# Attention stage: where VectorE masks the diagonal block of the next head group

## The diff under test

The mask is no longer multiplied in when the loop reaches the own block. At the end of head group hg, between the copy of the context and the wait for the denominators' broadcast, VectorE masks the own block of group hg + 1: block n + 1 for the groups of slot 0, block n + 2 for the others, n being the last block of group hg. Before, only the groups of slot 0 were masked there. The mask itself and its wait for the exp are as they were, and so is everything on the other engines.

```diff
@@ attn_dve
         self.dve_mask(v, 0, 0)
         for k, g, b, first, last, n, hg in self.blocks():
-            if k and b == k:
-                self.dve_mask(v, n, hg)
             if last:
                 v.wait_ge(s["pv"], n + 1)
...
                 v.tensor_copy(out=sb["ctx_sb"][:], in_=self.ctx_bank).then_inc(s["ctx_cp"], 1)
-                if hg < 3:
-                    self.dve_mask(v, n + 1, hg + 1)
+                if hg + 1 < 32:
+                    self.dve_mask(v, n + 1 if hg + 1 < 4 else n + 2, hg + 1)
                 v.wait_ge(s["den_bc"], hg + 1)
                 v.reciprocal(sb["rc_sb"][:], self.bc_bank).then_inc(s["den_rc"], 1)
```

## The program it belongs to

```python
scores = jnp.einsum('bhtd,bhsd->bhts', q, k) + _alibi(t)[None]
scores = scores / math.sqrt(DQ)
scores = 30.0 * jnp.tanh(scores / 30.0)
scores = jnp.where(causal[None, None], scores, -jnp.inf)
probs = jax.nn.softmax(scores, axis=-1)
ctx = jnp.einsum('bhts,bhsd->bhtd', probs, v)
```

## The kernel as it stood

| | before |
|---|---|
| time, median of 3 runs | 2763.12 us (2763.1 to 2766.03) |
| profiled execution: time, span of the slowest core | 2764.76 us, 2762.9 us |
| TensorE matmul, busy over the span | 2420.0 us (88%) |
| VectorE, busy | 1758.0 us (64%) |
| ScalarE, busy | 1571.1 us (57%) |
| 700 to 800 us: TensorE, VectorE, ScalarE busy, granted clock | 64.84, 61.57, 69.98 us, 0.84 |
| 900 to 1000 us: the same | 67.87, 62.51, 75.41 us, 0.86 |

### Its profile

The page is one execution under the profiler, slowest core; times in us unless marked ns, Lnnn a source line. Parts: engine busy times, 40 slices in busy tenths (PEclk is TensorE's granted clock), DMA queues, the critical chain, the costliest instruction groups (busy, mean ns, idle before and its releaser), DMA issues.

```text
span 2762.9 us, 39173 instructions; the slowest of 8 cores (2753.4 to 2762.9 us)
## 1 busy us (share of the span) xinstructions
PE 2420.0 (88%) x13508; PEld 1057.5 (38%) x13508; DVE 1758.0 (64%) x2238; ACT 1571.1 (57%) x1264; POOL 368.3 (13%) x438
## 2 busy tenths in 40 slices
PE   1999997656666666799899999999999999999999
PEld 1555442111221222244244444444444444444444
DVE  3777355666666666234877777777777777656564
ACT  2555213356667777844266666666666666646462
POOL 0000000000000000000322322222223222000000
PEclk9999997687888888999899999999999999999999
DMA  7443344222332332177244444444444446555550
GB/s 176 150 150 138 67 73 72 39 42 51 54 61 46 60 65 51 17 165 194 44 72 70 69 69 70 69 70 69 69 70 70 70 71 118 123 107 123 107 115 31
DMA packets 63120, 231.21 MB, mean 84 GB/s; under 512 B 7760, under 2 KB 8144, under 8 KB 58832
## 3 DMA queue, kind: packets, MB, share of 16 engines
q0 software_dynamic: 42624, 155.21, 34.0%
q1 hardware_dynamic: 20304, 73.50, 7.6%
HBM read 367.09 MB, written 16.78 MB: 139 GB/s over the span
## 4 chain that ended last, share of the span: by engine, by line
PE 73%; DVE 10%; issue 8%; ACT 6%; DMA 2%; SPq 1%; DVEq 0%; POOL 0%; ACTq 0%; POOLq 0%
PE pq L1195 23%; PE pq L1259 16%; PE pf4t L1195 6%; PE pq L436 4%; PE pq L568 4%; PE pq L869 4%; DVE rc_sb L757 4%; ACT p4b L735 4%; PE pq L630 3%; DVE part L790 3%; PE pf4t L458 2%; PE pf5t L458 2%; ACT u L724 2%; PE pf7t L1085 2%; PE pf7t L709 2%
## 5 line engine op out<-in xcount | busy, mean ns | idle before, releaser
L1195 PE MATMUL pq<-ln2x,slots 128*128 128x512 bf16 x1968 | 526.6, 383 | 10.9 <-DVE ln2x L984 10.8
L724 ACT ACTIVATE u<-pq 128x2048 f32<-128x2048 f32 (+1 forms) x144 | 249.9, 1735 | 232.1 <-PE pq L635 171.9
L1195 PE MATMUL pq<-ln2x,slotsb 128*128 128x512 bf16 x1280 | 338.7, 379 | 0.0
L1259 PE MATMUL pq<-hn,slots 128*128 128x512 bf16 x1472 | 319.7, 379 | 0.0
L1070 ACT ACTIVATE ab<-slots 128x2048 bf16<-128x2048 bf16 x122 | 232.3, 1904 | 133.7 <-DVE slots L1154 79.5
L1151 DVE TENSOR_TENSOR ab<-ab,sc 128x2048 bf16<-128x2048 bf16 x192 | 278.3, 1449 | 20.7 <-DVE ab L1149 0.9
L1195 PEld LDWEIGHTS pq<-ln2x,slots 128*128 128x128 bf16 x1968 | 189.7, 98 | 231.7 <-issue 28.6
L1318 ACT ACTIVATE sqb<-hn 128x512 bf16<-128x512 bf16 x128 | 80.6, 629 | 319.0 <-DVE hn L1338 224.9
L1149 DVE TENSOR_TENSOR ab<-ab,th 128x2048 bf16<-128x2048 bf16 x192 | 237.5, 1237 | 26.2 <-DVE th L1127 25.9
L735 ACT ACTIVATE p4b<-u 128x2048 bf16<-128x2048 f32 (+1 forms) x144 | 253.3, 1760 | 0.0
L1072 ACT ACTIVATE slots<-slots 128x2048 bf16<-128x2048 bf16 x122 | 233.1, 1910 | 11.7 <-ACT ab L1070 0.7
(11 more groups left out here) (140 smaller groups left out, 3281.0 us busy)
## 6 DMA issues: line engine op xcount, KB each, us to landing
slots<-w POOLq DMA_DIRECT2D x122, 512.0 KB, 5.1
slotsb<-w POOLq DMA_DIRECT2D x70, 512.0 KB, 5.2
xt<-x_all SPq DMA_DIRECT2D x32, 1024.0 KB, 6.0
aw<-w POOLq DMA_DIRECT2D x64, 512.0 KB, 6.2
wqh<-wq POOLq DMA_DIRECT2D x16, 512.0 KB, 6.3
xt_own<-xt_own SPq DMA_DIRECT2D x16, 512.0 KB, 7.5
x1s<-x SPq DMA_DIRECT2D x16, 512.0 KB, 6.9
x1l<-x1s SPq DMA_DIRECT2D x16, 512.0 KB, 6.4
```

The source lines that it names most:

```text
L724: a.activation(out=sb[f"u4{n % 2}"][:, 0:1280 if own[n] else 2048], in_=src, func=AF.Tanh, scale=CS).then_inc(s["tanh"], 1)
L1195: mm = pe.matmul(self.f1_out(m, tc), self.slot(m)[:, dc * 128:(dc + 1) * 128], self.half("ln2x", dc, tc), start=(dc == 0), stop=(dc == 15))
L1259: mm = pe.matmul(self.f2_bank[2 * (d % 2) + tc], w[:, k * 128:(k + 1) * 128], hn[:, hc * OWN + tc * 512:hc * OWN + tc * 512 + 512], start= ...
```

## Timing with the edit

Run time went down by 4.6%.

The changed kernel took 2636.44 and 2637.42 us, against 2763.10 us and more before: a ratio of 0.954, 95% interval 0.9512 to 0.9568. In the profiled execution six of the eight cores took 2607 to 2614 us; the time was set by cores 6 and 7.

The account below looks back on a forecast made before the run. It took ScalarE's tanh and exp to bound attention, starved while TensorE waits for VectorE's mask. Gains of 95 and 50 us, 145 together, less 7, gave 2625 us, range 2598 to 2655.

Parts of the forecast that it names:

- The place of the mask: In attention, the mask would run at about 706.15 to 706.8, inside VectorE's 1.92 us wait for the broadcast, leaving the reciprocal in place.
- The feared opposite: Own block's exp lands after the broadcast; mask delays reciprocal some 1 us in 28 groups, copies late: 2775 us; slower 0.02.
- The sum: Attention gain over the head groups: 95 us plus 50 us, 145 us together, less 7 us for late copies.
- the long groups: 16 groups of five to eight blocks: ScalarE has no other sizeable gap, so each gives 5.9 us, 95 us together.
- the short ones: 12 groups of two to four blocks: VectorE becomes the limit; 2, 4.5 and 6 us a group, 50 us together.
- The four groups of slot 0: The first four head groups of attention keep their order, with no gain counted for them.
- The deduction of 7 us: Taken off the gain for VectorE being late with the copies where three reductions fall into a group.
- VectorE as the next limit: In groups of two to four blocks, VectorE's work takes about 11.5 to 15 us a group, against 13.5 to 22 before.

## Afterwards

### Why the prediction was right, and where its parts were off

**The outcome and its cause.** The kernel became faster by 4.6% (2763.1 to 2636.4 us, ratio 0.954), and 5.1% (0.9489) when the same kernel was run again. The main cause is that TensorE no longer stops at the own block of 28 of the 32 head groups for a mask that VectorE had queued behind a reciprocal, a product and usually a weight reduction. Before, these stops were 161.1 us in 27 waits; after, there are none, and ScalarE's tanh, the work they starved, idled 85.5 us instead of 232.1 on the same core. With the mask of the 28 later groups left out entirely, the kernel took 2615 to 2618 us, and its attention ended only 3.6 us earlier than with the change. So at most these 3.6 us are left to be had from the mask.

**The place of the mask: right.** The prediction put the mask into VectorE's wait for the broadcast denominators, starting at the end of the own block's exp and delaying nothing. In the trace after, that exp ended at 668.88, the mask ran from 668.99 for 0.63 us, and the reciprocal still waited 0.76 us for the broadcast. The feared opposite, an exp that lands after the broadcast and holds up the reciprocal, did not appear: in every one of the 32 groups on core 1 VectorE still waited for the broadcast, 0.32 us at the least and 28.4 us together.

**The sum: right in total, 144.0 us against 145 less 7.** The prediction added 95 us for the long groups, where nothing but the mask was to starve the tanh, and 50 us for the short ones, where VectorE was to become the limit. The 16 groups of five to eight blocks gave 88.2 us against 95 predicted. Those of five to seven blocks gave 5.9 to 6.6 us each, those of eight only 3.4, because the first two gave 6.2 each and the last two 1.5 and -0.4. The term that was mis-sized is these last two: no reductions are left there, so their waits had been 2.52 us and not 6.05. The 12 groups of two to four blocks gave 54.2 us against 50: 3.8, 3.9 and 5.9 us a group, where 2, 4.5 and 6 were taken. So the terms for groups of two and of eight blocks erred in opposite directions, by some 7 and 10 us. The four groups of slot 0 were to stay as they are and ended 1.6 us earlier. The deduction of 7 us for copies that come late behind reductions was not measured by itself, but the thing exists: after the change the tanh still waited 12.1 us over the groups of five to eight blocks, and the longest of these waits, 2.87 us, came where two reductions had held up the copies.

**VectorE as the next limit: right for groups of two and three blocks, hardly for those of four.** For the groups of two to four blocks the prediction gave VectorE 11.5 to 15 us a group; they took 11.0, 13.5 and 15.5. With the reductions beside them cut to a quarter, the attention ended another 28.2 us earlier, and the groups of two and three blocks gave 10.4 and 12.6 us of that. Those of four gave 4.5: their 62.07 us held 54.95 of VectorE's work and 53.91 of ScalarE's, so without the first the second was almost as long.

**What the prediction did not separate: the clock.** It counted the whole 5.95 us of the tanh's wait as lateness of the mask. Part of it was TensorE's clock. After the 6.05 us stop the granted clock was 0.50 (1.2 of 2.4 GHz), and the scores took 1.77 us instead of 1.02. With 20 useless matmuls filling the stop and the mask as late as before, the attention was 36.8 us shorter and the kernel took about 2722 us. So about a quarter of the 144 us is clock. The sum held because the row of the tanh's wait contained both. The Trainium skill ("TensorE: Matmul & The Clock Gate", Part 1) says that the array's default state is throttled and activity releases it; this trace agrees, with 0.50 behind the stop and 1.00 over the changed kernel's groups of five blocks.

**Which of VectorE's work had held up the mask.** With the mask moved ahead of the reduction of 3.6 us but left behind reciprocal and product, the kernel took 2661.5 us and the attention gained 99.4 of the 144.0 us: the reduction was the larger part, the reciprocal and product the rest. The wait was then 2.53 us instead of 6.05, yet it cost 1.6 us a group on average. In five of the 16 groups of five to eight blocks the clock stayed up behind it, and the tanh waited 0.95 us; in the other eleven it fell, and the tanh waited 2.28 to 3.04 us.

**The distance from 2625 to 2636 us, and the luck in it.** Two misses went opposite ways. Six cores took 2607 to 2614 us. Core 1 of them, whose profile the prediction was worked out from, became 149.1 us shorter where 138 were forecast: 144.0 in the attention and 5 in the projection behind it, which the prediction did not touch. The other two cores ran that projection at a granted clock of 0.81, with matmuls of 437 ns instead of 379, and ended 21 us later. Run again, the same kernel took 2618.4 to 2623.1 us without that. The Trainium skill ("TensorE: Matmul & The Clock Gate", Part 1) describes a peak-current limit at 13/16 of the clock that takes a whole die when three of its cores run dense matmuls. The level agrees with the 0.81 here, the extent does not: cores 6 and 7 had it, while cores 4 and 5 of the same die, with TensorE nearly as busy, stood at 1.00 and took 2609.8 and 2607.2 us. What sets it off in this kernel was not found.

### What to carry to other kernels

When an engine with an ordered list has both short work that another engine waits for and long work that nobody waits for soon, issue the short one as soon as its input exists, best in a wait that the engine has anyway. To price it, take the idle time of the starved engine and not of the waiting one, group by group, and look for groups in which the long work is missing. A stop of TensorE can also cost at its far side, in matmuls at half clock, as most of the stops here did. That part shows if the stop is filled with other matmuls and the rest left alone, or if groups with the same stop are compared by the clock behind it.

### What the runs showed of the hardware that had not been expected

- Stops of one length did not have one price. With the mask ahead of the reduction only, TensorE stood 2.53 us in each of the 16 groups of five to eight blocks. Behind eleven of these stops it ran slowly (granted clock 0.50, scores up to 1.89 us), behind five at full speed (1.04 us). With 4.49 us of extra matmuls ahead of the rest of the stop, mostly 1.68 us, the scores took 1.04 us or less in 20 of 26 groups.
- Between 1.00 and 0.50 there was a third level. For the whole projection two cores of one die showed 0.81 and 437 ns a matmul, while the other two cores of that die and all four of the other showed 1.00 (379 ns on core 0); from 1220 us on core 7, in the next stage, was at 1.00 too.
